# A vision block with routed experts: group loops written out, three shared up products side by side, ranks of three tiles in one comparison

## What was changed

The loops over the groups on the sync engine, TensorE, ScalarE and VectorE are unrolled into straight code. In a turn, TensorE issues the shared up products of all three tiles between the first and second score products, and the transposes of the next input rows ahead of the first value product; ScalarE makes the three copies and VectorE the three products without other work between them. The ranks compare three tiles in one instruction in place of three.

```diff
@@ -523,7 +523,7 @@
             for k in range(2):
                 sp.dma_start(slots[k][DUMMY:SLOTS, :].rearrange("(r p) c -> p r c", p=T),
                              pads_sb[:, EXPERTS:PADS, k:k + ROW]).then_inc(s_dummy, 16)
-            with sp.Fori(0, (GROUPS - 3) // 2) as i:
+            for i in range((GROUPS - 3) // 2):
                 turn(i * 2, 0, True)
                 turn(i * 2 + 1, 1, True)
             for g in range(GROUPS - 3, GROUPS):
@@ -1023,14 +1023,12 @@
                     gate(i)
                 scores_t(i + 1, 0)
                 if not first:
-                    shared_up(i, 0)
-                    shared_up(i, 1)
+                    for u in range(GT):
+                        shared_up(i, u)
                 scores_t(i + 1, 1)
-                values(i + 1, 1 - par, 0)
-                if not first:
-                    shared_up(i, 2)
                 if front:
                     rows_t(i + 2, after=None if first else i)
+                values(i + 1, 1 - par, 0)
                 scores_t(i + 1, 2)
                 values(i + 1, 1 - par, 1)
                 if front:
@@ -1049,7 +1047,7 @@
                 project(i + 1, not first)
 
             turn(-1, 1, True, first=True)
-            with pe.Fori(0, (GROUPS - 2) // 2) as i:
+            for i in range((GROUPS - 2) // 2):
                 turn(i * 2, 0, True)
                 turn(i * 2 + 1, 1, True)
             turn(GROUPS - 3, 0, True)
@@ -1435,7 +1431,7 @@
                     high_parts(i + 2)
 
             turn(-1, 1, True, first=True)
-            with act.Fori(0, (GROUPS - 2) // 2) as i:
+            for i in range((GROUPS - 2) // 2):
                 turn(i * 2, 0, True)
                 turn(i * 2 + 1, 1, True)
             turn(GROUPS - 3, 0, True)
@@ -1983,15 +1979,11 @@
 
                 cmp = g_cmp[:, :, 0:n * n].rearrange("p r (a c) -> p r a c", a=n)
                 eq = g_eq[:, :, 0:n * n].rearrange("p r (a c) -> p r a c", a=n)
-                for r in range(GT):
-                    other = values[:, r, :][:, None, :].broadcast_to([T, n, n])
-                    own = values[:, r, :][:, :, None].broadcast_to([T, n, n])
-                    dve.tensor_tensor(cmp[:, r, :, :], other, own, ALU.is_gt)
-                    last = dve.tensor_tensor(eq[:, r, :, :], other, own, ALU.is_equal)
-                link(last)
-                for r in range(GT):
-                    last = dve.tensor_tensor(eq[:, r, :, :], eq[:, r, :, :], tri, ALU.mult)
-                link(last)
+                other = values[:, :, None, :].broadcast_to([T, GT, n, n])
+                own = values[:, :, :, None].broadcast_to([T, GT, n, n])
+                dve.tensor_tensor(cmp, other, own, ALU.is_gt)
+                link(dve.tensor_tensor(eq, other, own, ALU.is_equal))
+                link(dve.tensor_tensor(eq, eq, tri[:, None, :, :].broadcast_to([T, GT, n, n]), ALU.mult))
                 link(dve.tensor_tensor(g_cmp[:, :, 0:n * n], g_cmp[:, :, 0:n * n], g_eq[:, :, 0:n * n], ALU.add))
                 link(dve.tensor_reduce(g_rank[:, :, 0:n], cmp, AX.X, ALU.add))
 
@@ -2100,9 +2092,8 @@
                 if front:
                     rows(i + 2, par, loads)
                 if not first:
-                    shared_product(i, (0, 1))
+                    shared_product(i, range(GT))
                     gate_probs(i)
-                    shared_product(i, (2,))
                     shared_limits(i)
                     gate_groups(i)
                     shared_gated(i)
@@ -2128,7 +2119,8 @@
             turn(0, 0, 2, None)
             turn(1, 1, 2, 96)
             steps[0] = 0
-            with dve.Fori(1, (GROUPS - 2) // 2) as i:
+            for i in range(1, (GROUPS - 2) // 2):
+                steps[0] = 0
                 base[0] = i * (2 * STEPS_OF_A_GROUP) + (FIRST_STEPS + STEPS_OF_FIRST_GROUP + 1)
                 turn(i * 2, 0, i + 2, i * 96)
                 turn(i * 2 + 1, 1, i + 2, i * 96 + 96)
```

## What the kernel has to compute

```python
# 1: tokens, attention of 12 heads within each image
tokens = patches @ W_map.T + b_map;  tokens = concat(class_token, tokens) + positions
h = tokens + attention(layernorm_of_an_image(tokens) * ln_w + ln_b)
h = concat(cls_tok, h)
# 2: attention of 12 heads ACROSS the 64 images, for each of the 198 positions
x = layernorm(h);  q, k, v = split(x @ in_proj.T + bias)
h = h + (softmax(normalize(q) @ normalize(k).T * exp(min(logit_scale, log 100))) @ v * head_scale) @ out_w.T + out_b
# 3: a shared feed-forward and the two best of eight experts for each token
x = layernorm(h);  scores = softmax(x @ gate_w.T)
s = scores + gate_b                       # 4 groups of 2 experts: the best 2 groups by their sum,
idx = top2(s where its group is kept)     # then the best 2 experts of these
shared = swiglu((x @ Ws1 + Bs1) * (x @ Ws3 + Bs3)) @ Ws2 + Bs2
out = h + sum_k scores[idx_k] * expert[idx_k](x) + shared
```

## The kernel as it stood

| | before |
|---|---|
| median of 3 runs | 3766.62 us (3746.25 to 3777.63) |
| the profiled execution | 3759.55 us, span 3757.7 us |
| TensorE matmul busy | 3137.9 us (84%) |
| VectorE busy | 2489.3 us (66%) |
| ScalarE busy | 1965.5 us (52%) |
| GpSimd busy | 829.3 us (22%) |
| from 1780 to 2990 us: TensorE, VectorE, ScalarE busy | 987.4, 902.3, 669.5 of 1210 us |
| the same stretch: granted TensorE clock | 0.84 of full speed |

### One profiled run, no edit

One profiled execution on the slowest core, in us unless ns is written; L12 is line 12 of the kernel. 1 busy time (PEld: TensorE's weight loads), 2 busy tenths in 40 slices (PEclk: granted clock), 3 DMA queues, 4 the chain that ended last, 5 costly groups with the idle time before them and its releaser, 6 DMA issues.

```text
span 3757.7 us, 89883 instructions
## 1 busy us (share of the span) xinstructions
PE 3137.9 (84%) x28231; PEld 2668.5 (71%) x28232; DVE 2489.3 (66%) x8313; ACT 1965.5 (52%) x5023; POOL 829.3 (22%) x804
## 2 busy tenths in 40 slices
PE   6799889899989989986888888888888888599994
PEld 5677777777777777765766666666666667498884
DVE  4666666666666666665777777777777777566662
ACT  2455555555555555544555555555555555366663
POOL 1100000000000000001222222222222222267785
PEclk8999999999999999997888888888888888699997
DMA  2101101101110110101000000000000000166667
GB/s 73 44 26 32 32 24 32 32 24 32 32 28 28 32 32 24 32 17 28 26 26 26 26 26 26 26 26 26 26 26 26 26 26 26 52 101 102 101 102 151
DMA packets 138826, 150.45 MB, mean 40 GB/s; under 512 B 19633, under 2 KB 122049, under 8 KB 138472
## 3 DMA queue, kind: packets, MB, share of 16 engines
q1 hardware_dynamic: 96904, 107.12, 10.6%
q0 software_dynamic: 40608, 40.93, 6.9%
q10 hardware_dynamic: 1152, 0.80, 0.1%
HBM read 85.03 MB, written 73.47 MB: 42 GB/s over the span
## 4 chain that ended last, share of the span: by engine, by line
PE 55%; DVE 24%; issue 10%; ACT 9%; DVEq 1%; POOL 1%; SPq 0%; DMA 0%; ACTq 0%; POOLq 0%
PE bank L599 7%; PE bank L1107 6%; DVE row_max L1785 5%; PE bank L819 4%; PE bank L697 3%; PE bank L879 3%; PE bank L703 3%; PE bank L979 3%; PE bank L884 3%; PE bank L625 2%; ACT work_r L1199 2%; PE bank L1126 2%; PE bank L822 2%; PE bank L959 2%; PE bank L686 2%
## 5 line engine op out<-in xcount | busy, mean ns | idle before, releaser
L1217 ACT ACTIVATE work<-bank 99x396 f32<-99x396 f32 x768 | 346.9, 501 | 540.6 <-PE bank L703 539.5
L1785 DVE TENSOR_REDUCE row_max<-bank 99x2 bf16<-99x396 f32 x768 | 401.5, 564 | 111.9 <-PE bank L686 107.2
L1547 POOL TENSOR_TENSOR work_r<-work,work_r 99x384 fp32r<-99x384 f32 x128 | 110.0, 875 | 1462.2 <-ACT work_r L1199 1462.2
L1642 POOL DMA_INDIRECT acc<-work x216 | 337.7, 1564 | 110.5 <-ACT work L1490 56.2
L697 PE MATMUL bank<-work_r 128*99 128x396 f32 x768 | 318.3, 414 | 39.6 <-DVE row_max L1785 29.7
L844 PE MATMUL bank<-ident_sb,work_r 128*128 128x128 f32 x1188 | 238.3, 378 | 117.8 <-POOL work_r L1584 117.8
L686 PE MATMUL bank<-work_r 128*99 128x198 f32 x1536 | 262.6, 280 | 88.3 <-DVE row_max L1785 82.1
L844 PEld LDWEIGHTS bank<-ident_sb,work_r 128*128 128x128 f32 x1188 | 207.1, 201 | 151.2 <-ACT work_r L1314 63.1
L703 PEld LDWEIGHTS bank<-neg_ident,row_max 99*99 99x99 bf16 x3072 | 266.3, 127 | 42.7
L1350 ACT ACTIVATE work<-bank 64x256 f32<-64x256 f32 x594 | 227.6, 383 | 124.9 <-PE bank L896 103.6
L599 PE MATMUL bank<-work 128*99 128x192 f32 x1536 | 282.5, 335 | 1.2 <-ACT work L1175 1.2
(11 more groups left out here) (239 smaller groups left out, 7699.4 us busy)
## 6 DMA issues: line engine op xcount, KB each, us to landing
work<-in_x SPq DMA_DIRECT2D x64, 588.0 KB
work<-slots SPq DMA_DIRECT2D x216, 97.0 KB, 2.2
h_dram<-work SPq DMA_DIRECT2D x64, 148.5 KB
work<-h_dram SPq DMA_DIRECT2D x198, 48.0 KB
acc<-work SPq DMA_DIRECT2D x198, 48.0 KB
out<-acc SPq DMA_DIRECT2D x4, 2376.0 KB, 20.5
acc<-work POOLq DMA_INDIRECT x216, 3.6
slots<-work,slot_i POOLq DMA_INDIRECT x198
```

What stands on the lines that cost most here:

```text
L1217: act.activation(probs[:, pair_slot(u, p), b, :], bank[4 + b][0:B, 0:2 * SEQ], ACT.Exp)\
L1642: pool.indirect_dma_start(acc[:, :], bass.IndirectOffsetOnAxis(ap=xs[:, r, b, ROW - 1:ROW].bitcast(U32), axis=0), y_x[:, r, b, :], None, c ...
L1785: dve.tensor_reduce(row_max[:, u, b, 2 * p:2 * p + 2], bank[2 + b][0:B, 0:2 * SEQ].rearrange("p (e s) -> p e s", e=2), AX.X, ALU.max).then ...
```

## Measured

Change in run time: -1.4%.

| | before | after |
|---|---|---|
| median | 3762.68 us (3746.25 to 3777.63) | 3708.48 us (3705.26 to 3715.03) |
| ratio, 95% interval | | 0.9859 (0.9814 to 0.9904) |
| profiled execution, span | 3759.55 us, 3757.7 us | 3705.94 us, span 3704.1 us |
| TensorE, VectorE, ScalarE busy | 3137.9, 2489.3, 1965.5 us | 3109.3, 2459.9, 1961.4 us |

(The median before is now over four executions, with one more than the 3766.62 us above.) The time fell by 54 us, 1.4% (0.96% to 1.86%). Nearly all of it lies in the turns over the groups. VectorE makes the low part of the expert input once a turn, so the first and last start of that instruction frame 32 turns: from 1775.9 to 3246.8 us before (1470.9 us, 46.0 us a turn), from 1775.3 to 3194.4 us after (1419.1 us, 44.3 us a turn). The last of the 32 has no input rows and takes only 31 to 32 us.

What follows compares the result with a forecast made beforehand. The prediction took a ring from TensorE through the copies and VectorE back to TensorE, no single engine, as the bound. Loops 46, order 38 and clock 6 us off 3767 us gave 3677 us, range 3620 to 3728.

Steps and rivals of the forecast that it cites:

- second term: Shared up products on TensorE: issuing the third earlier saves 1.2 us net a turn, 38 us over 32 turns.
- The loops: Group loops: VectorE's 2.11 us gap every second turn and slower products behind it; unrolling saves 14 x 3.3 = 46 us.
- The order: Third shared up product earlier: 1.81 us TensorE idle against about 0.7 us later exponentials; 38 us saved over 32 turns.
- The ranks: Ranks on VectorE: some 1.8 us shorter per group, but VectorE then waits 3.4 us for TensorE; nothing counted.
- The clock: Less clock lost, named beside the shorter ranks on VectorE: 6 us saved.
- The other side: Straight code's fetch costs 2.11 us every turn, plus about 2 us TensorE stall: 3835 us; chance of slower 0.05.
- The sum: Whole kernel: 3767 - 46 - 38 - 6 = 3677 us.
- the ring: TensorE's attention products, copies of last queries and keys, VectorE's norms, low parts and residual, back to TensorE; idle counts fully.

## Looking back

### Why the prediction was right in sum, and wrong in its second term

The main cause of the measured gain is the loops, VectorE's first of all. With the four loops written out and nothing else changed the kernel took 3691.9 us against 3755.5 us, 64 us less; with VectorE's loop alone it took 3716.1 us, 39 us less. The whole change, beside its own runs of the kernel before, gave 54 us (3762.7 to 3708.5); against the 3755.5 us of the experiments it is 47 us. The new order of the shared up products takes about 16 us back: 3708.2 us with the order and the loops, 3691.9 us with the loops alone.

**The loops: right in mechanism, too small.** The prediction read a gap of 2.11 us on VectorE at every second turn, took the turn behind it (48.66 us) against a turn that is written out (45.34 us), and said 14 x 3.3 = 46 us. The gap was real: VectorE's 30.4 us of idle time at the loop end vanished, and TensorE's wait for the copies behind it fell from 48.2 to 19.1 us. The term measured 64 us: 39 us for VectorE's loop, from which it was read, and 24 us that it put at nothing.

The reading itself was off, and by luck not by much. The turn of 48.66 us starts behind one gap and ends ahead of the next, so it holds none; and it is measured from the products of the second tile to those of the third. From third to third it is 48.06 us (2225.92 to 2273.98), 2.7 us more than a written-out turn, with no gap in it. The gap comes on top, in the other turn of the body, which takes 47.5 us (2273.98 to 2321.49). In the chain of waits of the kernel before (L862 is the score products, "issue" the gap):

```profile
2225.92 1.28 PE bank L862 x40
...
2317.20 2.10 issue
...
2321.49 1.28 PE bank L862 x40
```

The two turns of the body take 95.6 us there, 4.9 us more than two of 45.34 us; over 14 passes that would have been an estimate of 68 us (the gap itself stands 13 times in the trace).

What was missed is the loop of TensorE: with it written out beside VectorE's the time was 3698.4 us, 18 us below VectorE's alone by the medians and 13 us by the ratios to the kernel before, so the size is rough. The trace shows no gap of that size there. It shows the transposes of the input rows starting about 0.15 us sooner in each turn (they wait 51.3 us in all, not 55.3 us), and turns that settle into another pattern: pairs of 46.9 and 45.3 us with VectorE's loop alone out, mostly pairs of 46.7 and 42.1 us with TensorE's out too. Over all turns the same products, some 10,890, took 1189.2 us with VectorE's loop alone out and 1152.7 us with all four out, at a granted clock of 0.85 and 0.87.

How shifts of 0.15 us move TensorE between its two clock levels, 1.2 and 2.4 GHz, was not isolated. That the turns changed their level with TensorE's loop is what their busy times and clocks show: 37.4 us of products at 0.84 against 34.4 us at 0.91 in the shorter turn of a pair. The Trainium skill, "TensorE: Matmul & The Clock Gate", section "Terms", gives the penalty of time at the low level as about half of that time. By that and the granted clocks of 0.85 and 0.87, as an estimate, low time fell from 0.30 x 1436.7 = 431 us to 0.26 x 1394.2 = 362 us, and half of the difference is 34 us; the products became 36.6 us shorter, so the trace agrees within the rounding of the clock, which is worth some 7 us on each side.

**The order: wrong.** The prediction put the copy of the third up product early, counted the 1.81 us that TensorE idled before the transposes as saved, set 0.7 us for later exponentials against it, and took 38 us. Alone, the order changed nothing that can be told (3762.3 us against 3755.5, ratio 0.9996 to 1.003), and with the loops out it cost 16 us. The step that failed is "Put earlier, the copy is done while the scores run". The third tile's up product shares its bank with the first tile's, so it waits for VectorE's product of the first tile, and that stands behind the norm of the next input rows. Before, the second score products and the first value products filled that time. Now they stand behind the wait, and TensorE waits there in 16 of the 32 turns, 1.8 us on average: in a turn whose third up product runs at the full clock (1.32 us) TensorE reaches the next projection 8.0 us after it begins the third up product (2233.28 to 2241.25), and with the old order it was 6.0 us (2263.50 to 2269.55, in the kernel with the loops out and nothing else). Such a turn takes 44.0 us in place of 42.3 (in most cases 42.1). In chain lines of that kernel with the old order:

```profile
2252.88 0.70 DVE work_r L1921
...
2262.22 0.96 DVE work L1883 x3
2263.18 0.27 DVE work L2065
2263.50 1.32 PE bank L979 x6
...
2269.55 1.49 PE bank L819 x4
...
2295.15 1.92 DVE work_r L1921 x3
```

The wait was not removed but moved: 53.3 us ahead of the transposes became 29.1 us ahead of the third up product and 17.2 us ahead of the third scores. That VectorE's row to the first product bounds the turns of 44.0 us is shown twice. They take 44.0 us with 33.8 us of products (granted clock 0.96) and with 37.0 us (0.88) alike. And six operations of 0.16 us fewer in the norm, on that row, made them 1.2 us shorter and the kernel 50 us faster, 3658.0 us, most of it again through shorter products (1135.1 us against 1175.7). But it does not bound every turn. The full turns of the profiled executions, from low part to low part:

| kernel | its 31 full turns |
|---|---|
| loops written out, old order | 13 of 42.1 to 42.3 us, 8 of 43.7 to 43.9, 10 of 46.7 |
| the changed kernel | 9 of 43.9 to 44.0 us, 14 of 44.4, 8 of 45.6 to 47.0 |
| the changed kernel, shorter norm | 22 of 42.8 to 43.2 us, 9 of 44.4 to 44.5 |

So the new order makes the fastest turns 1.9 us longer and leaves fewer of the slowest; on balance it loses. The turns of 44.4 us run at a granted clock of 0.85, have no wait for the first product, and did not shorten with the norm. The chain of the old order runs through the same row (lines above), and a shorter norm was not tried with it, so how much of the 50 us belongs to the new order is open.

**The ranks: right.** The prediction counted nothing for them, since VectorE waits 3.4 us a turn behind them for TensorE. With the ranks one tile at a time again, VectorE worked 26 us more and the kernel took 3708.2 us, as with them in one comparison (3708.5 us).

**The clock: a term of 6 us, far too small.** The products became 22.8 us shorter in the change, and 9 to 46 us lay in them between one kernel of the experiments and the next.

**The other side: one half did not come, the other did.** The prediction's strongest case against itself was a gap of 2.11 us in every turn of straight code, plus a stall of TensorE at the third up product of about 2 us (of which its sum took 1 us a turn). Straight code on four engines showed no such gap: of VectorE's 30.4 us of idle time without a releaser 0.2 us is left in the turns once the four loops are out, and every set of loops that was written out made the kernel shorter. ScalarE's and the sync engine's loops were not tried by themselves. The stall did come, up to 2.4 us long and 29.1 us in all, and is what the order cost where the prediction's sum had a gain.

**The sum: near by luck.** The prediction took 46 + 38 + 6 = 90 us off; beside the kernel before of 3755.5 us the change took off 47 us. Of the 43 us that are missing, the order is 54 (38 taken as saved, 16 lost), the loops are 18 the other way, and the 6 us for the clock had no source of their own, since the ranks gave nothing. The forecast of 3677 us was only 31 us low because it started from 3767 us, some 11 us above what the kernel before then measured. Two errors of opposite sign hid each other: with the loops at their measured 64 us and the order as predicted it would have been 3659 us.

### What to carry to other kernels

Here the hardware loops were paid mostly by the engine that was on the ring when the loop's end came; look for idle time without a releaser at the loop's line, and try writing out that engine's loop first. Compare turns from like mark to like mark and over the whole body of the loop, or the gap is counted in the wrong turn. Before moving an operation ahead, list all that it waits for, the reuse of its buffer too, and where the engine that frees the buffer stands in its own order: work that ran during a wait is lost as filler when it is put behind it. Where TensorE changes its clock within each turn, a microsecond saved or lost on another engine can be worth more or less than itself, so price such changes by the products' busy time over many turns, not by one turn.

### What the runs showed of the hardware that was not expected

The end of a loop of two turns left VectorE idle for 2.24 us by the timeline of the kernel before, at the instruction behind it, though the profile shows nothing that it waited for:

```profile
2220.55 1.08 DVE L1883 TENSOR_SCALAR work<-work,mv,rstd 128x192 f32<-128x192 f32 x3
2223.87 1.91 DVE L1921 CAST work_r<-bank 64x512 fp32r<-64x512 f32 x3 [2.24 <-issue]
```

The Trainium skill, "Advanced Engine Details and Errata", section "Control Flow Timing", gives about 51 ns for a branch and 108 ns for a compare and branch. The measurement here is some twenty times that, and it decides for a loop's end of this length; what fills the rest of it no run here shows.

Shortening one engine's row by 1.2 us a turn, 38 us over 32 turns, made the kernel 50 us faster. In the profiled executions the turns became 47.0 us shorter, with 40.6 us less in TensorE's products, at a granted clock of 0.90 against 0.87.

A turn of the changed kernel took 44.0 us at a granted clock of 0.96 and at 0.88, though its products took 33.8 and 37.0 us: where another engine's row sets the length, 3 us of faster products bring nothing.
